# Two adaLN layers with attention and experts: layer-norm passes move from VectorE to GpSimd, evictions in layer 1 from ScalarE to VectorE

**Trace summary.** The page is one execution under the profiler, slowest core; times in us unless marked ns, Lnnn a source line. Parts: engine busy times, 40 slices in busy tenths (PEclk is TensorE's granted clock), DMA queues, the critical chain, the costliest instruction groups (busy, mean ns, idle before and its releaser), DMA issues.

```text
span 2256.8 us, 27630 instructions
## 1 busy us (share of the span) xinstructions
PE 1977.4 (88%) x8784; PEld 915.4 (41%) x8784; DVE 1562.1 (69%) x2384; ACT 1646.5 (73%) x1742; POOL 619.3 (27%) x508
## 2 busy tenths in 40 slices
PE   6778989888898987777899899898998998998999
PEld 2223334333343332323344444444444444444456
DVE  5666676676766665766777878778778778786443
ACT  3356666666666664787898989898898989889932
POOL 1202222313233321121133232231241332323235
PEclk8578999999999998888999999999999999999999
DMA  4221333424243332021254444443452543534656
GB/s 126 74 73 61 89 119 95 124 85 122 90 118 111 104 95 61 19 72 55 60 179 125 127 143 129 137 153 103 140 178 78 171 136 113 162 119 142 190 161 205
DMA packets 153485, 262.03 MB, mean 116 GB/s; under 512 B 14912, under 2 KB 48576, under 8 KB 153344
## 3 DMA queue, kind: packets, MB, share of 16 engines
q1 hardware_dynamic: 152048, 259.07, 37.6%
q10 hardware_dynamic: 1296, 1.20, 0.2%
HBM read 241.73 MB, written 21.89 MB: 117 GB/s over the span
## 4 chain that ended last, share of the span: by engine, by line
PE 59%; DVE 20%; ACT 10%; issue 8%; DMA 2%; POOL 0%; DVEq 0%; ACTq 0%; SPq 0%; POOLq 0%
PE ps L866 14%; PE ps L856 8%; DVE mx L1168 7%; PE ps L764 6%; PE ps L793 6%; PE ps L858 6%; PE ps L857 6%; PE ps L734 4%; DVE sil L1271 4%; ACT pr L958 2%; ACT sil L1029 2%; DVE pr L1197 2%; PE ps L777 1%; ACT pr L964 1%; DVE kst L1149 1%
## 5 line engine op out<-in xcount | busy, mean ns | idle before, releaser
L1168 DVE TENSOR_REDUCE mx<-ps 128x2 f32<-128x1024 f32 x512 | 625.4, 1222 | 210.7 <-PE ps L764 207.2
L641 POOL TENSOR_TENSOR sil<-sil,wbr 128x512 f32<-128x512 f32 x384 | 487.8, 1291 | 649.5 <-ACT sil L1029 379.4
L856 PE MATMUL ps<-hhi,wl 128*128 128x512 f32 x832 | 486.7, 585 | 50.5 <-DVE kst L1149 19.3
L866 PE MATMUL ps<-sil,wl 128*128 128x512 f32 x832 | 456.2, 630 | 21.3 <-DVE sil L1271 17.5
L1271 DVE TENSOR_TENSOR sil<-sil,ps 128x512 f32<-128x512 f32 x416 | 284.7, 684 | 179.5 <-PE ps L858 173.8
L956 ACT ACTIVATE pr<-ps 128x1024 f32<-128x1024 f32 x256 | 261.7, 1022 | 194.2 <-PE ps L770 191.4
L764 PE MATMUL ps<-kst,qst 32*128 32x512 f32 x1024 | 268.8, 519 | 128.8 <-DVE mx L1168 59.6
L1029 ACT ACTIVATE sil<-ps 128x512 f32<-128x512 f32 x416 | 248.3, 599 | 157.4 <-PE ps L858 151.3
L857 PE MATMUL ps<-hlo,wl 128*128 128x512 f32 x832 | 331.8, 399 | 0.0
L858 PE MATMUL ps<-hhi,wl 128*128 128x512 f32 x832 | 331.2, 398 | 0.0
L1197 DVE SCALAR_TENSOR_TENSOR pr<-pr,ps 128x1024 f32<-128x1024 f32 x256 | 310.4, 1212 | 25.9 <-ACT pr L958 25.4
(11 more groups left out here) (161 smaller groups left out, 1633.2 us busy)
## 6 DMA issues: line engine op xcount, KB each, us to landing
wl<-wsc SPq DMA_DIRECT2D x416, 320.0 KB, 3.0
wbr<-w_rows SPq DMA_DIRECT2D x320, 256.0 KB, 3.8
wsc<-sil SPq DMA_DIRECT2D x52, 256.0 KB, 3.5
sil<-in_ffg SPq DMA_DIRECT2D x13, 256.0 KB, 3.2
wsc<-in_ffd SPq DMA_DIRECT2D x13, 256.0 KB, 3.9
sil<-in_ffu SPq DMA_DIRECT2D x13, 256.0 KB, 3.7
pr<-in_xT SPq DMA_DIRECT2D x8, 256.0 KB, 2.7
xa<-in_xT SPq DMA_DIRECT2D x8, 256.0 KB, 3.3
```

Source lines behind the costliest of these rows:

```text
L641: nc.gpsimd.tensor_tensor(v, v, wbr[:, e % WBR, :], ALU.mult).then_inc(S["t_r"], 1)
L856: mm(m, w[0], hhi[:, p % 2, :], start=True, stop=False)
L866: mm(ps[:, B_ACC, :], wl[:, n % RING, 4, :].bitcast(F32), sil[:, sil_slot(n), :], start=(c == 0), stop=(c == CHUNKS[layer(p)] - 1)).then_i ...
L1168: ve.tensor_reduce(mx[:, n // PAIRS % 2, q, j:j + 2], ps[:, B_S:B_S + 2, :], AX.X, ALU.max).then_inc(S["s_red"], 1)
```

**Starting point.**

| | before |
|---|---|
| median of 3 runs | 2255.89 us (2251.68 to 2264.19) |
| the profiled execution | 2258.59 us, span 2256.8 us |
| PE busy | 1977.4 us (88%) |
| ACT busy | 1646.5 us (73%) |
| DVE busy | 1562.1 us (69%) |
| POOL busy | 619.3 us (27%) |
| chain that ended last | PE 59%, DVE 20%, ACT 10%, issue 8% |

**Computes.**

```python
h = _layernorm(x) * (1 + ca) + sa            # first norm of a layer
x = x + ga * attention(h)                    # layer 0: softmax; layer 1: stablemax3
h = _layernorm(x) * (1 + cb) + sb            # second norm of a layer
x = x + gb * experts(h)                      # layer 0: 8 experts, top 2; layer 1: 32, top 4, and a shared one

# stablemax3, layer 1: x <= 0 after the row maximum is taken off
neg = 1.0 / (1.0 - x * (1.0 - 0.5 * x * (1.0 - x / 3.0)))
attn = neg / sum(neg)

# experts, layer 1
h = silu(flat @ gate_w) * (flat @ up_w)
out = (top4(h @ down_w) * scores).sum() + silu(flat @ sgate) * (flat @ sup) @ sdown
```

**Patch.** Three steps go from DVE to POOL with the same arithmetic: `norm0` and `norm1` (a multiply by the reciprocal deviation, then a scale and shift into h) and `h_lo` (h less its rounded high half). In layer 1 two steps go from ACT to DVE: `o_copy`, the eviction of a group's attention output, and `a_copy`, the eviction of the turned heads. In layer 0 they stay on ACT. The table of places is changed at a few entries, and phase 8 (the first of layer 1) gets a row of its own for attention; `late` is 0.0 everywhere and so adds nothing.

```diff
 PLAN = [layer 0:
-  "set3": 0.516, "gate_step": 0.032
+  "set3": 0.498, "gate_step": 0.039, "late": 0.0
   layer 1:
-  "set3": -0.045
+  "set3": -0.033, "late": 0.0
+  new row 5, phase 8: as layer 1, but "set3": -0.045, "w_tr": 0.981 (layer 1: 1.042)

+def plan(p):
+    return PLAN[5] if p == NB else PLAN[layer(p)]

@@ gpsimd
+                elif kind == "norm0":
+                    i = n - NB
+                    o0 = M_PER + M_SA
+                    pool.wait_ge(S["rstd0"], i + 1)
+                    pool.wait_ge(S["cent0"], i + 1)
+                    nc.gpsimd.tensor_tensor(xc0[:, :], xc0[:, :], sq0[:, :], ALU.mult).then_inc(S["norm0"], 1)
+                    pool.wait_ge(S["norm0"], i + 1)
+                    if i >= 1:
+                        pool.wait_ge(S["q_mm"], NG * n)
+                        pool.wait_ge(S["v_mm"], n)
+                    nc.gpsimd.tensor_scalar(h[:, :], xc0[:, :], ..., ALU.mult, ALU.add).then_inc(S["hr0"], 1)
+                elif kind == "norm1":
+                    pool.wait_ge(S["rstd1"], n + 1)
+                    pool.wait_ge(S["cent1"], n + 1)
+                    nc.gpsimd.tensor_tensor(xc1[:, :], xc1[:, :], sq1[:, :], ALU.mult).then_inc(S["norm1"], 1)
+                    pool.wait_ge(S["norm1"], n + 1)
+                    nc.gpsimd.tensor_scalar(h1[:, :], xc1[:, :], ..., ALU.mult, ALU.add).then_inc(S["hr1"], 1)
+                elif kind == "h_lo":
+                    pool.wait_ge(S["hr1"], n + 1)
+                    pool.wait_ge(S["hhir"], n + 1)
+                    wait(pool, "u_mm", chunk0(n - 1) if n >= 2 else 0)
+                    nc.gpsimd.tensor_tensor(hlo[:, n % 2, :], h1[:, :], hhi[:, n % 2, :].bitcast(F32), ALU.subtract)\
+                        .then_inc(S["hlor"], 1)
@@ scalar
-                elif kind == "o_copy":
+                elif kind == "o_copy" and n < HALF:
...
-                elif kind == "a_copy":
+                elif kind == "a_copy" and n < NB:
...
@@ vector
+                elif kind == "o_copy" and n >= HALF:
+                    dve.wait_ge(S["pv"], QUADS * (n + 1))
+                    dve.wait_ge(S["o_tr"], n)
+                    ve.tensor_copy(o[:, :], ps[:, B_PV, :]).then_inc(S["o_c"], 1)
+                elif kind == "a_copy" and n >= NB:
+                    dve.wait_ge(S["a_tr"], n + 1)
+                    dve.wait_ge(S["proj"], n)
+                    ve.tensor_copy(ao[:, :], shared("a_tr", n)).then_inc(S["a_ev"], 1)
...
-  the same norm0, norm1 and h_lo, on dve
```

More of the change, by code:

```diff
@@ L133, in window @@
     return LEN0 * HALF + GAP + LEN1 * (GROUPS + 1 - HALF) + 8.0 + LENT * (w - GROUPS - 1), LENT
-PLAN = [{"k": -0.62, "q": -0.474, "set0": 0.24, "set1": 0.332, "set2": 0.424, "set3": 0.516, "set4": 0.601,
+PLAN = [{"k": -0.62, "q": -0.474, "set0": 0.24, "set1": 0.332, "set2": 0.424, "set3": 0.498, "set4": 0.601,
          "set5": 0.7, "set6": 0.792, "set7": 0.887, "shift": 0.84, "pv": 3.421, "out": 1.112, "out_tr": 0.647,
          "v": 0.057, "a_tr": 0.2, "proj": 0.3, "mean": 0.433, "var": 0.586, "route": 0.754, "route_exp2": 1.21,
-         "route5": 1.29, "w_tr": 1.4, "gate": 0.01, "gate_step": 0.032, "up": 0.6, "up_step": 0.182,
-         "weigh": 3.0, "down": 2.8},
+         "route5": 1.29, "w_tr": 1.4, "gate": 0.01, "gate_step": 0.039, "up": 0.6, "up_step": 0.182,
+         "weigh": 3.0, "down": 2.8, "late": 0.0},
+        {"k": -0.607, "q": -0.5, "set0": -0.4, "set1": -0.285, "set2": -0.17, "set3": -0.033, "set4": 0.075,
+         "set5": 0.185, "set6": 0.3, "set7": 0.415, "shift": 2.7, "ln": 0.493, "ln_step": 0.128, "pv": 4.8,
+         "out": 0.963, "out_tr": 0.9, "v": 0.204, "a_tr": 0.103, "proj": 0.124, "mean": 0.317, "var": 0.5,
+         "route": 0.66, "route5": 0.896, "w_tr": 1.042, "mean0": -3.675, "var0": -3.356, "gate": 0.01,
+         "gate_step": 0.038, "up": 0.356, "up_step": 0.064, "weigh": 1.24, "down": 4.373, "late": 0.0},
+        {"score": 0.008, "score_step": 0.134},
+        {"gate": 0.252, "gate_step": 0.044, "up": 0.649, "up_step": 0.128, "weigh": 2.271, "down": 2.969,
+         "late": 0.0},
+        {"gate": 0.049, "gate_step": 0.111, "up": 0.208, "up_step": 0.112, "weigh": 4.915, "down": 2.809,
+         "late": 0.0},
         {"k": -0.607, "q": -0.5, "set0": -0.4, "set1": -0.285, "set2": -0.17, "set3": -0.045, "set4": 0.075,
@@ L145 @@
          "out": 0.963, "out_tr": 0.9, "v": 0.204, "a_tr": 0.103, "proj": 0.124, "mean": 0.317, "var": 0.5,
[L146 to L150, removed]
+         "route": 0.66, "route5": 0.896, "w_tr": 0.981}]
 SPLIT = [(4, 4, 4, 4), (10, 10, 9, 7)]
@@ L171, in strips_at @@
         return w + d * (PLAN[2]["score"] + PLAN[2]["score_step"] * u)
-    return w + d * PLAN[(g - LEAD) // HALF]["set%d" % u] if u < PAIRS else strips_at(g, u - 1) + 1.8
+    return w + d * plan((g - LEAD) // NG)["set%d" % u] if u < PAIRS else strips_at(g, u - 1) + 1.8
 def program():
@@ L214, in program @@
         w, d = window(g)
-        z = PLAN[l]
+        z = plan(p)
         ws, ds = window(g - LEAD)
@@ L321, in program @@
             z = PLAN[l] if p < NB - 1 or NB <= p < PHASES - 1 else PLAN[3 if p < NB else 4]
-            gate, up = w + d * (z["gate"] + z["gate_step"] * i), w + d * (z["up"] + z["up_step"] * i)
+            gate, up = w + d * (z["gate"] + z["gate_step"] * i), w + d * (z["up"] + z["up_step"] * i + (z["late"] if k == 0 else 0))
             put(gate, "gate", n)
@@ L634, in emit @@
                     nc.gpsimd.tensor_tensor(v, v.bitcast(F32), shr[:, :].bitcast(F32), ALU.add).then_inc(S["sh_q"], 1)
+                elif kind == "norm0":
[8 more added lines that the diff above has]
+                        pool.wait_ge(S["v_mm"], n)
+                    nc.gpsimd.tensor_scalar(h[:, :], xc0[:, :], modb[:, i, o0 + 1:o0 + 2], modb[:, i, o0:o0 + 1], ALU.mult,
+                                     ALU.add).then_inc(S["hr0"], 1)
+                elif kind == "norm1":
+                    l, b = divmod(n, NB)
+                    o0 = l * M_PER + M_SB
+                    pool.wait_ge(S["rstd1"], n + 1)
+                    pool.wait_ge(S["cent1"], n + 1)
+                    nc.gpsimd.tensor_tensor(xc1[:, :], xc1[:, :], sq1[:, :], ALU.mult).then_inc(S["norm1"], 1)
+                    pool.wait_ge(S["norm1"], n + 1)
+                    nc.gpsimd.tensor_scalar(h1[:, :], xc1[:, :], modb[:, b, o0 + 1:o0 + 2], modb[:, b, o0:o0 + 1], ALU.mult,
+                                     ALU.add).then_inc(S["hr1"], 1)
+                elif kind == "h_lo":
[4 more added lines that the diff above has]
+                        .then_inc(S["hlor"], 1)
                 elif kind == "weigh":
@@ L965, in emit @@
                         .then_inc(S["ln_p"], 1)
+                elif kind == "o_copy" and n < HALF:
+                    act.wait_ge(S["pv"], QUADS * (n + 1))
+                    wait(act, "o_tr", n)
+                    nc.scalar.activation(o[:, :], ps[:, B_PV, :], ACT.Copy).then_inc(S["o_c"], 1)
+                elif kind == "a_copy" and n < NB:
+                    act.wait_ge(S["a_tr"], n + 1)
+                    wait(act, "proj", n)
+                    if n == 0:
+                        act.wait_ge(S["ka_d"], KA_ALL)
+                    nc.scalar.activation(ao[:, :], shared("a_tr", n), ACT.Copy, scale=modb[:, n, M_VAL:M_VAL + 1])\
+                        .then_inc(S["a_ev"], 1)
                 elif kind == "recip":
@@ L971, in emit @@
                     nc.scalar.activation(v, v, ACT.Exp, scale=-1.0).then_inc(S["ex_p"], 1)
-                elif kind == "o_copy":
-                    act.wait_ge(S["pv"], QUADS * (n + 1))
-                    wait(act, "o_tr", n)
-                    nc.scalar.activation(o[:, :], ps[:, B_PV, :], ACT.Copy).then_inc(S["o_c"], 1)
-                elif kind == "a_copy":
[L977 to L985, removed]
                 elif kind == "sq0":
@@ L1229, in emit @@
                     ve.tensor_tensor(xc0[:, :], xn[:, :], shared("mean0", n), ALU.subtract).then_inc(S["cent0"], 1)
[L1230 to L1241, removed]
                 elif kind == "cent1":
@@ L1245, in emit @@
                     ve.tensor_tensor(xc1[:, :], xe[:, n % 2, :], shared("mean1", n), ALU.subtract).then_inc(S["cent1"], 1)
[L1246 to L1260, removed]
                 elif kind[:5] == "route" and kind not in ("route_mm", "route_exp", "route_exp2"):
```

**Effect.** New time over old: 0.9962, so close to no change.

The kernel now takes 2249.32 us (median of 20 runs, 2244.78 to 2254.58) against 2255.73 us before (median of 20). The ratio is 0.9962, with a 95% interval of 0.9950 to 0.9973: 6.4 us or 0.38% faster, where 17 us had been forecast. The profiled executions are 2245.0 and 2256.8 us long, so they differ by 11.8 us. Single executions of one kernel scatter by more than the gain, so the medians are what counts.

What follows compares the result with a forecast made beforehand. TensorE and ScalarE were taken as nearly full for most of each layer 1 head group, with VectorE taking over once per phase. Norms 13 and 2 us plus evictions 3 us made about 17 off 2256: 2239 us, range 2223 to 2256.

Steps and rivals of the forecast that it cites:

- the new places: Changed table of places, setting each engine's order of steps: said to shift few orders and priced at nothing.
- Norms off VectorE, layer 1: Layer 1 phases: 3.3 us of VectorE work removed per phase, half coming back as time, 8 x 1.6 = 13 us.
- two neighbouring stretches: Layer 1, around second norm, next first norm and router: VectorE said to take over, busy 8.93 of 10, then 7.65 of 8 us.
- Norms off VectorE, layer 0: Layer 0 phases, VectorE less full: 2.0 us of work removed per phase, 0.3 us credited, 2 us in all.
- Evictions: Layer 1 output and turned-head evictions leave ScalarE for VectorE, which has room: 0.1 us per group, 3 us.
- GpSimd's longer chain: Variance to h: grows by 0.5 to 1.5 us on GpSimd, expected hidden because the gates reading h stand in the next group.
- the class within 0.5%: Outcome class for whole kernel time: within 0.5% 0.30, against faster by over 0.5% 0.58 and slower 0.12.

Runs made afterwards that it cites:

- the other two entries: Single table entries of layer 0, each alone on the old kernel: set3 at 0.498, 2259.02 us against 2258.07, ratio 0.9993; gate_step at 0.039, 2252.42 us, ratio 0.9985.

**Why the range held and the reasons didn't.**

**The main cause.** The forecast put the gain into the moves and priced the new places at nothing ("shift few orders"). It was the other way round. With the new table alone and every step on its old engine the kernel took 2250.44 us against 2256.71, ratio 0.9976; with both moves and the old table it took 2259.15, ratio 1.0017. The orders do shift little: a handful of steps in some 7,000. But they stand at one place between the layers where TensorE, taking its steps in program order, waits for banks that others still hold. There the table takes 9.3 us out of 187.8 (six head groups) in the profile. One entry alone, which puts the turn of a group's shifts ahead of one gate and a pair of score products ahead of another, takes 6.5 of them. It removes a wait of 1.28 us, and with it a stretch of half clock right behind. The gain of the whole table is shown by time. That this entry brings most of it is read from single profiles: with this entry alone the kernel took 2252.42 us against 2258.07, ratio 0.9985, an interval of 0.9968 to 1.0002 that just holds 1.

**The clock.** In the old order TensorE was busy 13.48 of 16 us, with gaps of 0.34 and 1.28 us at the end, and the next 10 us had a granted clock of 0.66 and 31 matmuls. With that one entry it was busy 13.79 of 16 us with gaps of 0.34 and 0.37 us, and the clock stayed at 1.00 with 48 matmuls. So a wait on TensorE cost more than its own length, a term that the sum hadn't at all. Eight kernels with different parts of the change were profiled. The five with the old entry have a stretch of low clock at this place and the three with the new one have none, and the head group that starts there takes 25.2 us without it and 26.0 to 29.2 us with it. Why the stretch of low clock varies from 3.4 to 13.7 us among kernels whose order is the same there stays open.

**Norms off VectorE, layer 1: the step that failed.** The forecast took two neighbouring stretches as one. VectorE was busy 8.93 of 10 us and then 7.65 of 8, TensorE lost its time in the second, and the 3.3 us of norm work were credited by half, 13 us over the layer. But the norms stand in the first stretch, and the second is the router's chain. After the change VectorE is at 6.73 of 10 us in the first, and in the second still at 7.62 of 8, with TensorE at 5.38 us as before (5.47). What was full in the first stretch was ScalarE, busy 9.97 of 10 us in both kernels. The router's logits were ready 0.44 us earlier, but its exponential started at the same moment, 10.64 us behind the query eviction, in both: ScalarE was in a 1.9 us reciprocal pass. These are the rows, the timeline of ScalarE before:

```profile
1560.28 1.90 ACT L971 ACTIVATE pr<-pr 128x2048 f32<-128x2048 f32 x1
1562.08 0.29 ACT L1016 ACTIVATE ex<-lg 128x128 f32<-128x128 f32 x1
```

And after, where everything stands 14.39 us earlier:

```profile
1545.89 1.90 ACT L1019 ACTIVATE pr<-pr 128x2048 f32<-128x2048 f32 x1
1547.69 0.29 ACT L1050 ACTIVATE ex<-lg 128x128 f32<-128x128 f32 x1
```

With the norms alone moved the kernel took 2255.05 us against 2256.71, ratio 0.9987 (0.9972 to 1.0002), an interval that holds 1; the 15 us forecast for both layers would have been 0.993. What is left of the 13 us shows only when groups with equal low clock are compared: the group that holds a layer 1 router and 6.8 us of low clock takes 42.0 to 42.5 us with the norms on VectorE and 41.5 to 41.8 us with them on GpSimd. That is some 0.6 us for each phase and, as an estimate, 5 us for eight, and it doesn't show in the time of the steady part (898.6 us against 894.8 in single executions, which scatter by 5 us).

**Norms off VectorE, layer 0.** 2 us were forecast, and they aren't shown. The 22 groups of steady layer 0 are 1.7 us shorter after the change and 1.3 us with the norms alone, but also 1.7 us shorter with the new table alone, which leaves the norms on VectorE and changes no order there. In three of the five steady phases the group that holds the router is longer in every profile that has the norms on GpSimd: 28.6 to 28.9 us against 28.4 to 28.5. Part of the work that left VectorE came back, as the last section shows.

**Evictions.** 3 us were forecast, on the ground that ScalarE waits for TensorE right behind them. With the evictions alone moved the kernel took 2259.96 us against 2256.71, ratio 1.0007 (0.9989 to 1.0026): no gain shown, and the 3 us would have been 0.9987. One group of each layer 1 phase is about 0.1 us longer in every profile that has them on VectorE. Here the work was taken from an engine that waits right behind it anyway; the 0.1 us for each group shouldn't have been credited.

**GpSimd's longer chain.** It was forecast as hidden, and at the layer 1 router looked at it was: the router's product started 14.86 us earlier (1544.13 and 1558.99 us), 0.47 us more than the lead of that place, not later. The scale and shift was priced too high: it takes 768 ns on GpSimd, not 1280. "GPSIMD Engine Reference" of the Trainium skill, in its section "Elementwise — side-by-side cycle accounting", gives 769 ns measured for 512 elements as its best case, and a higher cost for two inputs. The trace agrees with both: 768 ns here with one input, 1282 ns for the multiply with two.

**The sum.** 13 + 2 + 3 us, which is 18, and nothing for the places were given as about 17; 6.4 were measured, and the table alone brings as much. 2249.32 us lies inside the range of 2223 to 2256, but that is luck: the range was wide enough for a gain of another origin. The outcome falls into the class within 0.5%, which had been given 0.30.

**What stays open.** The whole change has ratio 0.9962 and the new table alone 0.9976, with intervals that overlap, so whether the moves add anything on top of the new table isn't shown. The table's entries for phase 8 weren't run alone; they are the 1.2 us or so of the 9.3 that the other two entries, 1.6 and 6.5 us, leave over, if the three add up. Nor is it shown why both moves with the old table are slightly slower (1.0017); its profile has 34.1 us of low clock in steady layer 1 against 10.2 before, but with the norms alone moved it is 34.1 us too, at a ratio below 1.

**What to carry to other kernels.**

Before crediting work taken from a busy engine, find in the timeline what the next dependent step waited for: two stretches side by side can have different limits, and relief in the wrong one is worth nothing. Where a table or a priority sets each engine's order, list the orders before and after and look at every swap on the in-order engine, above all next to a shared bank. A wait of one microsecond on TensorE can cost several when its clock falls behind it, so price a seam between stages by its matmuls at either clock, and not by the wait alone. And before reading a difference between two traces, see how far two traces differ in a part that runs the same steps: here by 4 to 5 us.

**What the runs showed of the hardware that wasn't expected.**

Here a small VectorE operation with two SBUF inputs doesn't end beside a two-input GpSimd pass that began before it, but right behind its end. The timelines of GpSimd and VectorE at the router of a layer 0 phase, after:

```profile
589.38 1.28 POOL L670 TENSOR_TENSOR hlo<-h,hhi 128x512 fp32r<-128x512 f32 x1 [1.63 <-issue]
```

```profile
589.56 0.19 DVE L1311 TENSOR_REDUCE r<-lg 128x4 f32<-128x32 f32 x1
589.78 0.93 DVE L1312 TENSOR_TENSOR lg<-lg,r 128x32 f32<-128x32 f32 x1
590.75 1.22 DVE L1202 TENSOR_REDUCE mx<-ps 128x2 f32<-128x1024 f32 x1
```

The subtraction took 242 ns on average before. Here it takes 0.93 us and ends 0.05 us after GpSimd's pass (589.38 + 1.28 = 590.66, and 589.78 + 0.93 = 590.71). The same holds in all eight layer 0 phases: 0.93 to 1.17 us, with an end 0.04 to 0.05 us behind the pass. The reduction with one input ahead of it takes 0.19 us under the same pass. In all the subtraction costs VectorE 11.5 us instead of 3.9. So of the 2.0 us that leave VectorE in a layer 0 phase about 0.7 come back. The page "SBUF — State Buffer" of the Trainium skill says in "Who interferes with whom" that a VectorE instruction with two SBUF inputs contends with a GpSimd instruction that reads SBUF, and that of two that contend whichever began first holds the shared pair of ports to its end; the trace agrees. Moving SBUF passes from VectorE to GpSimd puts such passes beside the small steps that stayed.

Also, a phase of layer 1 that has a stretch of low clock behind its router loses less of it when the norms are on GpSimd. The group there takes 42.0 to 42.5 us with 6.8 us of low clock and the norms on VectorE, and 41.5 to 41.8 us with the norms on GpSimd. With 3.4 us of it the two are 41.0 to 41.2 and 40.3 to 40.6 us, and without it the group takes 40.5 us with the norms on VectorE. The cause wasn't tried.
